# One Trainium2 core, graph attention and a routed feed-forward network: each expert tile's W1 is loaded from the input instead of copied from a resident buffer

**Profiler page.** One profiled execution on the slowest core, in us unless ns is written; L12 is line 12 of the kernel. 1 busy time (PEld: TensorE's weight loads), 2 busy tenths in 40 slices (PEclk: granted clock), 3 DMA queues, 4 the chain that ended last, 5 costly groups with the idle time before them and its releaser, 6 DMA issues. The chain is left out here.

```text
span 2286.8 us, 52101 instructions
## 1 busy us (share of the span) xinstructions
PE 1926.1 (84%) x13317; PEld 1535.4 (67%) x13318; DVE 1370.3 (60%) x4724; ACT 1106.2 (48%) x2478; POOL 1133.7 (50%) x1130
## 2 busy tenths in 40 slices
PE   6469998999898989898894544299999999999993
PEld 5346666666665666666662433199999999999993
DVE  5257787777777778777776998233333333333331
ACT  3336666666666656665663555133333333333331
POOL 1377777777777777777740354412222222222221
PEclk9779999999999999999995555599999999999997
DMA  5444454444444444444426444312222222222224
GB/s 169 130 117 116 110 118 110 115 113 112 114 112 111 115 113 114 111 114 114 111 61 240 142 158 150 104 31 35 37 37 37 37 35 36 37 37 36 36 37 126
DMA packets 255536, 216.65 MB, mean 95 GB/s; under 512 B 155357, under 2 KB 222665, under 8 KB 255101
## 3 DMA queue, kind: packets, MB, share of 16 engines
q0 software_dynamic: 60144, 139.29, 25.4%
q1 hardware_dynamic: 188513, 65.59, 12.3%
q10 hardware_dynamic: 6828, 11.21, 1.5%
HBM read 175.35 MB, written 48.07 MB: 98 GB/s over the span
## 5 line engine op out<-in xcount | busy, mean ns | idle before, releaser
L561 POOL DMA_INDIRECT region<-table,idx x832 | 809.2, 973 | 273.4 <-issue 225.3
L625 ACT COPY region<-psA 128x384 f32 x832 | 566.8, 681 | 371.8 <-DVE tmp L759 307.2
L823 PE MATMUL psA<-region 128*128 128x129 f32 x3328 | 608.6, 308 | 2.0 <-DVE region L749 1.7
L823 PEld LDWEIGHTS psA<-region 128*128 128x128 f32 x3328 | 461.6, 201 | 68.9 <-issue 32.4
L1452 POOL DMA_INDIRECT summed<-ys,node x105 | 199.5, 1900 | 576.8 <-DVE ys L1521 576.8
L1572 PEld LDWEIGHTS psH_x<-xT_x,w1s 128*128 128x128 f32 x3360 | 394.1, 193 | 8.9 <-issue 3.7
L1572 PE MATMUL psH_x<-xT_x,w1s 128*128 128x128 f32 x3360 | 394.8, 276 | 3.1 <-DVE w1s L1528 2.5
L1560 PE MATMUL psY<-region,hT 128*128 x1680 | 380.1, 379 | 0.7 <-DVE yb L1518 0.7
L1560 PEld LDWEIGHTS psY<-region,hT 128*128 128x128 f32 x1680 | 311.2, 190 | 38.8 <-issue 1.1
L823 PE MATMUL psA<-region,Eb 128*8 128x129 f32 x1664 | 334.0, 284 | 0.0
L1486 ACT ACTIVATE hT<-psH_x,b1T 128x128 f32<-128x128 f32 x840 | 228.1, 382 | 63.1 <-issue 60.0
(11 more groups left out here) (214 smaller groups left out, 1710.4 us busy)
## 6 DMA issues: line engine op xcount, KB each, us to landing
xs<-slot_rows SPq DMA_DIRECT2D x105, 130.0 KB, 2.0
sdw<-sdst SPq DMA_DIRECT2D x832, 6.0 KB
region<-table,idx POOLq DMA_INDIRECT x832
region<-in_ffn_W SPq DMA_DIRECT2D x2, 4096.0 KB, 23.5
region<-in_ffn_W SPq DMA_DIRECT2D x8, 1024.0 KB, 9.0
xr<-in_x SPq DMA_DIRECT2D x8, 768.0 KB, 6.5
summed<-xr SPq DMA_DIRECT2D x8, 768.0 KB, 4.7
table<-row SPq DMA_DIRECT2D x5, 924.0 KB
```

Source lines behind the costliest of these rows:

```text
L561: nc.gpsimd.indirect_dma_start(G[:, b, t, :], None, table, bass.IndirectOffsetOnAxis(idx[:, b, t:t + 1], 0)).then_inc(gathered[b], 16)
L625: nc.scalar.copy(acc[:, :, bass.ds(values[0][t % QT], P)], columns(t)[:, :, 0:P]).then_inc(acc_copied, 1)
L823: last = nc.tensor.matmul(out, lhs, S[:, b, t, :], start=True, stop=True)
```

**Timings so far.**

| what | value |
| --- | --- |
| median of 3 runs | 2293.64 us (2291.02 to 2294.45) |
| the profiled execution | 2288.64 us, span 2286.8 us |
| busy share of the span | PE 84%, PEld 67%, DVE 60%, ACT 48%, POOL 50% |
| first product (L1572 PE) | x3360, 394.8 us, 276 ns each |
| second product (L1560 PE) | x1680, 380.1 us |
| VectorE's copy of W1 (L1528) | x105, 139.9 us, 1334 ns each |
| scatter-add (L1452 POOL) | x105, 199.5 us, 1900 ns each |
| chain that ended last | PE 33% of the span: L1572 17%, L1560 16%, L1551 1% |

**Reference program.**

```python
def _L0_ffn_ref(x, Wg, bg, W1, b1, W2, b2):       # W1: 8 x 256 x 1024, W2: 8 x 1024 x 256, float32
    xf = x.reshape(-1, D)
    top_w, top_i = jax.lax.top_k(xf @ Wg + bg, TOP_K)
    top_w = jax.nn.softmax(top_w, axis=-1)
    w_dense = jnp.sum(jax.nn.one_hot(top_i, E) * top_w[..., None], axis=1)
    out = jnp.zeros_like(xf)
    for e in range(E):
        h = jax.nn.gelu(xf @ W1[e] + b1[e], approximate=False)
        out = out + w_dense[:, e:e + 1] * (h @ W2[e] + b2[e])
...
x = x + _L0_gnn_ref(_layernorm(x), edge_index, W, a_src, a_dst, gamma, beta)
x = x + _L0_ffn_ref(_layernorm(x)[None], Wg, bg, W1, b1, W2, b2)[0]
```

**Modification.** The settling stage no longer loads W1. In the expert stage SyncE issues, for each tile, a load of W1[e] into the buffer of that tile, after the load of the tile's rows and after the first product of the tile two earlier has ended. VectorE's copy is gone, and TensorE waits for the load in its place.

```diff
--- before.py
+++ after.py
@@ -826,7 +826,7 @@
             run(pe, "pe", front, tile)
 
 
-def settle_stage(nc, acc, mvx, stdx, x, gamma, beta, Wg, bg, W1, W2, w1, w2, weights, slot_rows, blank_rows, total, tile_expert,
+def settle_stage(nc, acc, mvx, stdx, x, gamma, beta, Wg, bg, W2, w2, weights, slot_rows, blank_rows, total, tile_expert,
                  tile_expert_f, tile_row):
 
 
@@ -1010,9 +1010,6 @@
             sp.dma_start(wg[:, :, :], Wg.rearrange("(k p) e -> p k e", p=P)).then_inc(consts, 16)
             load(1)
             load(2)
-            for k in range(KD):
-                sp.dma_start(w1[:, k, :].rearrange("p (e n) -> p e n", e=E),
-                             W1[:, k * P:(k + 1) * P, :].rearrange("e p n -> p e n")).then_inc(weights, 16)
             m = 0
             for g, (t0, t1) in enumerate(GROUPS):
                 sp.wait_ge(x2_ready, first_pair[g + 1])
@@ -1377,7 +1374,7 @@
                              stop=True).then_inc(totals_ready, 1)
 
 
-def expert_stage(nc, slot_rows, total, tile_expert, tile_expert_f, tile_row, w1, b1, w2, b2, weights):
+def expert_stage(nc, slot_rows, total, tile_expert, tile_expert_f, tile_row, W1, b1, w2, b2, weights):
 
     with ExitStack() as ctx:
         def sb(name, shape, dt=F32):
@@ -1413,7 +1410,7 @@
         x_used = [sem(f"xs_used{b}") for b in range(2)]
         xT_copied = sem("xT_copied_x")
         h_ready = sem("h_ready")
-        w1_placed = sem("w1_placed")
+        w1_loaded = [sem(f"w1_loaded{b}") for b in range(2)]
         gelu_done = sem("gelu_done")
         sides_made = sem("sides_made")
         part_made = sem("part_made")
@@ -1457,11 +1454,15 @@
         @block.sync
         def _(sp):
             def load(j, b):
+                e = expert_of(sp, 2 * j + b)
                 first = sp.value_load(tile_row[0:1, bass.ds(2 * j + b, 1)], min_val=0, max_val=E * CAP)
 
                 wait(sp, x_used[b], j)
                 wait(sp, gate_made[b], j)
                 sp.dma_start(xs[:, b, :], slot_rows[bass.ds(first, P), :]).then_inc(x_loaded[b], 16)
+
+                wait(sp, h_ready, 2 * (2 * j + b - 1))
+                sp.dma_start(w1s[:, b, :, :], W1[bass.ds(e, 1), :, :].rearrange("o (k p) n -> p (o k) n", p=P)).then_inc(w1_loaded[b], 16)
 
             pairs(sp, EXP_TILES // 2, load)
             load(EXP_TILES // 2, 0)
@@ -1520,23 +1521,13 @@
                 dve.wait_ge(y_read, i + 1)
                 nc.vector.tensor_scalar(ys[:, b, :], yb[:, b, :], gate[:, b, :], None, ALU.mult).then_inc(y_done, 1)
 
-            def place(i, b):
-
-                e = expert_of(dve, i)
-
-                wait(dve, h_ready, 2 * (i - 1))
-                nc.vector.tensor_copy(w1s[:, b, :, :], w1[:, :, bass.ds(e * FF, FF)]).then_inc(w1_placed, 1)
-
             def body(i, b, q, first, last):
-                if not last:
-                    place(i + 1, 1 - b)
                 meta(i, b, q)
                 if not first:
                     finish(i - 1, 1 - b, q - 1 + b)
 
-            dve.wait_ge(weights, 16 * (KD + KF))
+            dve.wait_ge(weights, 16 * KF)
             dve.wait_ge(b2_loaded, 16)
-            place(0, 0)
             run(dve, body)
             finish(EXP_TILES - 1, 0, EXP_TILES // 2)
 
@@ -1562,7 +1553,7 @@
                 done.then_inc(y_ready, 1)
 
             def body(i, b, q, first, last):
-                pe.wait_ge(w1_placed, i + 1)
+                pe.wait_ge(w1_loaded[b], 16 * (q + 1))
                 pe.wait_ge(xT_copied, i + 1)
                 for n in range(2):
 
@@ -1582,7 +1573,7 @@
             nc.tensor.transpose(psY[:, 0, 0:E * KF], b1_rows[:, :], ident[0:E * KF, 0:E * KF]).then_inc(b1_turned, 1)
             turn_x(0, 0, 0)
             pe.wait_ge(b1_copied, 1)
-            pe.wait_ge(weights, 16 * (KD + KF))
+            pe.wait_ge(weights, 16 * KF)
             run(pe, body)
             down(EXP_TILES - 1, 0, EXP_TILES // 2)
 
@@ -1634,12 +1625,11 @@
         region = sb("region", [P, 3 * NPAD + W1_SIZE])
         acc = region[:, 0:3 * NPAD].rearrange("p (n k) -> p k n", k=3)
         spare = region[:, 3 * NPAD:]
-        w1 = spare.rearrange("p (k n) -> p k n", k=KD)
         w2 = region[:, 0:W2_SIZE].rearrange("p (m n) -> p m n", m=KF)
         edge_stage(nc, table, sdst, srcT, dstT, dst_prev, firsts, lasts, acc, spare, slot_rows, blank_rows)
-        settle_stage(nc, acc, mvx, stdx, x, gamma, beta, Wg, bg, W1, W2, w1, w2, weights, slot_rows, blank_rows, total,
+        settle_stage(nc, acc, mvx, stdx, x, gamma, beta, Wg, bg, W2, w2, weights, slot_rows, blank_rows, total,
                      tile_expert, tile_expert_f, tile_row)
-        expert_stage(nc, slot_rows, total, tile_expert, tile_expert_f, tile_row, w1, b1, w2, b2, weights)
+        expert_stage(nc, slot_rows, total, tile_expert, tile_expert_f, tile_row, W1, b1, w2, b2, weights)
         output_stage(nc, total, out)
```

**Estimate beforehand.** TensorE was taken to bound the expert stage; the terms 0 - 0 + 0 + 1 summed to +1 us, giving 2294.5 us, range 2288 to 2304.

**Outcome.** The kernel now needs 2.9% more time.

The kernel after takes 2358.48 us (median; 2353.66 to 2359.47), the kernel before 2292.33 us in the same comparison. The ratio is 1.0293, with a 95% interval of 1.028 to 1.0305: 66 us slower.

The account below looks back on a forecast made before the run.

Parts of the forecast that it names:

- what bounded the kernel: Expert stage: TensorE sets the time, busy for all 740.00 us of the stretch read, VectorE for 289 us.
- the copy was worth nothing: Expert stage: VectorE's copy lies off the path, so removing it gives 0 us.
- the load is in time: Each tile's 1 MB load lands in at most 5.9 us, with 10.7 us available, so no wait.
- the two small terms: Expert stage start: first products wait for the first load, -1 to +3 us; settling stage: 8 MB taken out, 0.
- when the load starts: The load for tile i+2 may start when the products of tile i end, at 1810.15.
- the delay of the add: W1 packets begin about when an add ends, at about 1811, delaying the scatter-add by under 0.5 us.
- the margin: The ring from scatter-add landing to next add has about 1 us to spare per period, which takes the delay.
- this very way to be slower: Loads stretch each add by 1.3 us or more: +0.3 us in 105 tiles, 32 us, 2326 us; slower 0.18.

Follow-up runs that it names:

- the ring cut: Kernel after, VectorE taking gates and node numbers into a small buffer without waiting for an add, load tied to VectorE's result read: 2295.53 us, ratio 1.0018.

**Why the prediction was wrong.**

**The cause, outright.** Each tile's 1 MB load of W1 was issued about 1 us before the scatter-add of the 128 result rows and filled the DMA engines when the add's packets were due. The add landed in 5.2 us (median) instead of 4.2. VectorE waits for that landing before it computes the next gates, finishes the next result and so releases the next add. This is a ring, one round of it for each tile, and it became longer than the 7.25 us that TensorE needs for a tile. From the first to the last of the 105 adds the kernel after took 817.9 us instead of 750.5: 67.4 us more, which covers the 66 us between the medians of the two kernels. With the load moved behind the add by a change of SyncE's order alone, the kernel took 2297.18 us (2291.03 before); with the load left in the add's way and the ring cut, 2295.53 us (2291.03); with the load added to the kernel before, which keeps its copy, 2351.18 us (2292.26). How the longer ring holds TensorE back was read only in part: the gates also release the load of the rows that TensorE transposes, and its second product now starts 0.83 us after those transposes, in the tile read, where it started 0.22 us after them before; no run tested this link by itself.

**Right: what bounded the kernel, and that the copy was worth nothing.** TensorE was busy for all 740 us of the stretch that was read, and with both the copy and, from the third tile on, the load gone the kernel took 2292.93 us against 2292.26.

**Right in its outcome: the load is in time.** It was put at 5.9 us at most and measured 5.5 us; TensorE waited for it hardly at all (3.3 us in the whole run, 2.7 of them at the first tile). But the prediction gave it 10.7 us to land. Issued at 1814.60 for a product that starts at 1820.64, it had 6.04 us, so about half a microsecond was to spare and not nearly 5.

**Right: the two small terms.** The first product of the expert stage began 1487.73 - 1478.75 = 8.98 us after the stage's first DMA issue before and 1491.96 - 1482.40 = 9.56 us after it now, +0.6 us where -1 to +3 was given. Taking the 8 MB of W1 out of the settling stage was put at 0: that first issue came at 1478.75 and 1483.78 us in the two kernels that load W1 there, and at 1480.49 to 1482.40 us in the four that don't, so no difference shows.

**Wrong, the step that failed first: when the load starts.** The prediction let the load go when the first product two tiles earlier ends, and so placed its packets behind the add. It did not follow SyncE's program order. There the row load stands ahead of the W1 load, and it waits for the gates of the tile two earlier, which VectorE computes only after an add has landed. In the kernel before, the gates are done about 0.8 us after VectorE goes on at 1811.90, so the load would have gone at about 1812.7 at the earliest, not at 1810.15. In the trace after, the product ends at 1804.86 + 3.73 = 1808.59, and the load goes out at 1814.60, right behind the row load at 1813.97; from 1500 to 2300 us SyncE waited 532.9 us for gates and 2.1 us for the product. The same event thus releases the load and, 1 us after it, the add: they meet in every tile, not by chance.

**Wrong: the delay of the add.** It was put at under 0.5 us. The medians went from 4.2 to 5.2 us, +1.0. That is already net of a gain: the add lands in 3.7 us with neither copy nor load, so the copy alone had cost it 0.5 us and the load alone costs it 1.5. The two do not add up: with both it lands in 5.1 us.

**Wrong: the margin.** VectorE's idle time before it adds the bias to the second product's result (1.28 and 0.84 us in two tiles) was taken as spare, about 1 us. In the kernel after, VectorE waits for nothing there and the gap is still 0.70 us in one tile and 0.69 on average, put down to issue. So only about 0.58 and 0.14 us were to spare, 0.36 us on average; by the averages over 100 tiles of each kernel it is 1.07 - 0.69 = 0.38 us. The other way round gives the same: in the kernel after, 1815.60 - 1812.95 = 2.65 us pass from the landing of one add to the issue of the next. With the 4.00 us that the add took ahead of the gap of 1.28 us, that makes 6.65 us against a tile of 7.25, 0.6 us to spare; with the 1805.11 - 1800.65 = 4.46 us ahead of the other, 7.11 us, and 0.14 us to spare.

**The sum as it should have been:** 1.0 us of delay less 0.36 us of margin is 0.64 us per tile, times the 104 rounds between 105 adds 67 us; measured 67.4. That it meets so closely is luck: the landing times are read to 0.1 us, which is 10 us over 104 rounds. The prediction named this very way to be slower, with 32 us, and gave it 0.18. It asked for a stretch of 1.3 us against 1 us to spare; a stretch of 1.0 us was enough, since 0.36 us was to spare.

The Trainium skill ("DMA: Bandwidth & Descriptors", section "Queues, rings and completion order") says that a DMA engine takes turns between the queues that have work for it and drains a whole packet, typically some 9 to 17 descriptors, before it turns to another. The trace agrees that both queues share the engines, and it shows an uneven sharing: in the 1.2 us up to 1819 they moved 108 of the profile's packets for the load and 13 for the add. The profile's packets are single pieces, 4 KB of the load or one row of 1 KB of the add, and need not be the skill's packets, so the two counts neither confirm nor refute the turns. Whether the add's packets were not ready or stood behind ones already taken up isn't settled here.

**What to carry to other kernels.**

A new transfer starts where the issuing queue's program order lets it (here 6.0 us after the product that it depends on had ended), so write down every wait that stands ahead of it there, those of the DMA before it too, and look at what else the same events release. For the margin take the sum of all steps around a ring, issue time included, and compare it with the bound; here a gap of 1.07 us before a step held 0.69 us of the engine's own issue time. Where a bulk load meets a short transfer that a ring waits for, tie the load to an event after the short one, or cut the ring with one more small buffer: here the first brought back all but 6 us of the 66, the second all but 4.5.

**What the runs showed of the hardware.**

VectorE's copy of 1 MB within on-chip memory slowed GpSimd's indirect add: the issuing instruction took 1555 to 2172 ns with the copy in the kernel (median 1672) and 1555 to 1646 without it (median 1556), and the add landed in 4.2 against 3.7 us. In two tiles in a row the longer instruction ended about 0.1 us after the copy: at 1800.65 + 2.17 = 1802.82 us, the copy at 1801.28 + 1.45 = 1802.73, and at 1807.90 + 1.67 = 1809.57 us, the copy at 1808.22 + 1.23 = 1809.45. The Trainium skill ("DMA: Bandwidth & Descriptors", section "SWDGE vs HWDGE vs iDMA") says that VectorE's two-port mode locks GpSimd out of the on-chip memory in which it writes descriptors; the longer instruction agrees with that, but that the copy ran in this mode was not shown.

When the 1 MB load and the add meet, the add pays and the load hardly does: issued 1 us ahead of the add, the load landed in 5.5 us and the add in 5.2; issued 2.4 us after it, the load in 5.3 us and the add in 3.8. With the ring cut and the load 0.5 us ahead, it was 5.0 us for the load and 5.4 for the add. With neither the load nor VectorE's copy the add landed in 3.7 us.
